# Graph network on one core: edge features summed by one-hot products from plain transfers, and the dot products of a Möbius scan taken five tiles at a time

### What does this kernel compute?

```python
# layer 2: every node takes its messages one after the other (Moebius sums of x[src] and -x[dst])
def mobius_add(x, y):
    x2, y2, xy = sum(x * x), sum(y * y), sum(x * y)
    num = (1.0 + 2.0 * xy + y2) * x + (1.0 - x2) * y
    return num / maximum(1.0 + 2.0 * xy + x2 * y2, EPS)
messages = mobius_add(x[src], -x[dst])
def body(out, em):
    m, idx = em
    return out.at[idx].set(mobius_add(out[idx], m)), None
total, _ = scan(body, zeros, (messages, dst))
...
# layer 4: the features of a node's edges are summed
agg = segment_sum(edge_attr, dst, num_segments=N)
h = relu(concatenate([x, agg]) @ W1 + b1)
```

### Which lines change?

Three things are done. First, each dot product of the scan becomes one multiplication over five tiles and one reduction over their result, both on VectorE, the second waiting for the first. Second, the coefficients are regrouped: `m_tab` holds (square − 1)·valid in the place of `valid`, and three of the small operations of a rank go. Third, `reads`, the feature gathers and their masks go; in their place the sums are formed for blocks of 32 nodes in the original order: SyncE loads 640 consecutive edges for each of 100 blocks by plain transfers, one-hot matrices made on VectorE during the second neighbour sum say which node an edge belongs to, and TensorE multiplies them. Code for blocks of more than 640 edges is added (`LongBlocks`), and it runs only if there are such. The sums are written to memory and gathered in degree order in later stages.

```diff
@@ edges of a block, in the stage that prepares windows @@
+                    pool.indirect_dma_start(block_ends[:], None, flat(ends_tab),
+                                            bass.IndirectOffsetOnAxis(ap=at_col[:, 0:1], axis=0)).then_inc(blocks_in, 16)
...
+                    dve.wait_ge(blocks_in, 16)
+                    part_blocks(s, dve, block_ends[:], block_local[:])
+                    dve.sem_inc(parted, 1)
...
+                    dve.wait_ge(laid, 2)
+                    keep_blocks(s, dve, block_ps, attr_col)
@@ one-hot matrices, in the second neighbour sum @@
+        def block_hots(s, dve, t, hots_of):
+            of = attr_col[:, :, t * QT:t * QT + QT].rearrange("p c q -> p q c").unsqueeze(3).to_broadcast([P, QT, CHUNKS, BLK])
+            s.go(dve.tensor_tensor(hots_of[:, t], iota_w[:].unsqueeze(1).unsqueeze(1).to_broadcast([P, QT, CHUNKS, BLK]), of,
+                                   ALU.is_equal))
...
                             step(s, dve, order[i], layer, sum_ps[:, i % 2, :], freed, updated)
+                            if layer == 1:
+                                block_hots(s, dve, order[i], hot16)
@@ the scan: SyncE @@
+                        def load_attr(g, u, first):
+                            if g:
+                                sp.wait_ge(added, g)
+                            for q in range(g * G * QT, (g + 1) * G * QT):
+                                at = sp.value_load(block_at[0:1, q:q + 1], min_val=0, max_val=E - ROOM)
+                                sp.dma_start(attr_rows[:, q - g * G * QT],
+                                             edge_attr[bass.ds(at, ROOM)].rearrange("(c p) d -> p c d", p=P)
+                                             ).then_inc(attr_in, 16)
                         clear_last_stage(sp)
-                        load_slots(sp, slot_node, slot, slots_in, rows_in, marker)
+                        load_slots(sp, slot_node, slot, slots_in, rows_in, marker, before=load_attr)
@@ the scan: GpSimd @@
-                            pool.wait_ge(offsets, u + 1)
-                            pool.wait_ge(added, u + 1)
-                            pool.sem_inc(marker, 1)
-                            for k in range(n):
-                                pool.indirect_dma_start(attr[k][:].rearrange("p r d -> p (r d)"), None, flat(edge_attr),
-                                                        bass.IndirectOffsetOnAxis(ap=offs[:, k:k + 1], axis=0)
-                                                        ).then_inc(attr_in[k], 16)
@@ the scan: TensorE @@
-                                for r in range(RB):
-                                    mm = pe.matmul(acc[:, g % 2, k * P:(k + 1) * P], ident[:], attr[k][:, r, :],
-                                                   start=False, stop=False, skip_group_check=True)
+                                for m in range(QT):
+                                    for c in range(CHUNKS):
+                                        mm = pe.matmul(acc[m * BLK:(m + 1) * BLK, g % 2, k * P:(k + 1) * P],
+                                                       hot32[:, k, m, c, :], attr_rows[:, k * QT + m, c, :],
+                                                       start=c == 0, stop=c == CHUNKS - 1)
@@ the scan: ScalarE @@
+                            act.activation(hot32[:], hot16[:, g * G:(g + 1) * G], ACT.Copy).then_inc(hots_in, 1)
...
-                                for k in mask_after.get(q, ()):
...
-                                        for r in range(RB):
-                                            a = act.activation(attr[k][:, r, :], attr[k][:, r, :], ACT.Copy,
-                                                               scale=val[:, k, r:r + 1])
@@ the scan: VectorE, dots @@
-                            for k in range(n):
-                                dotted[q % 2] = s.go(dve.tensor_tensor_reduce(
-                                    junk[:, k, :], rows[q][:, k, 0:D], X[:, g * G + k, :], 1.0, 0.0,
-                                    ALU.mult, ALU.add, sdd[q % 2][:, 1, k:k + 1]))
+                            s.link(TT(prod[q % 2][:, 0:n, :], rows[q][:, 0:n, 0:D], X[:, g * G:g * G + n, :], ALU.mult))
+                            dotted[q % 2] = s.go(dve.tensor_reduce(sdd[q % 2][:, 1, 0:n], prod[q % 2][:, 0:n, :], AX.X,
+                                                                   ALU.add))
@@ message @@
-                            s.go(TS(nn[i][:, 1, :], s2, -1.0, None, ALU.add))
...
-                            t = s.go(TT(den[i][:, 0, :], den[i][:, 0, :], valid, ALU.mult))
-                            yield
-                            s.need(t)
-                            t = s.go(TT(mix[i][:, 2:4, :], nn[i][:], each(den[i][:, 0, :], 2), ALU.mult))
+                            s.go(TT(al, nn[i][:, 0, :], den[i][:, 0, :], ALU.mult))
+                            t = s.go(TT(be, less, den[i][:, 0, :], ALU.mult))
@@ add_message @@
-                            for k in range(n):
-                                s.go(dve.tensor_tensor_reduce(junk[:, G + k, :], R[:, k, 0:D], O[:, g * G + k, :], 1.0, 0.0,
-                                                              ALU.mult, ALU.add, sums[:, g, 1, k:k + 1]))
+                            t = s.go(TT(junk[:, 0:n, :], R[:, 0:n, 0:D], O[:, g * G:g * G + n, :], ALU.mult))
+                            next(side, None)
+                            s.need(t)
+                            t = s.go(dve.tensor_reduce(sums[:, g, 1, 0:n], junk[:, 0:n, :], AX.X, ALU.add))
...
-                            t = s.go(TT(dn[:], p3[:, 0, :], p3[:, 1, :], ALU.add))
-                            next(side, None)
-                            s.need(t)
-                            xy = quad[:, 1, :]
-                            t = s.go(TT(xy, dn[:], p3[:, 2, :], ALU.add))
+                            xy = quad[:, 1, :]
+                            t = s.go(dve.tensor_reduce(xy, p3[:].rearrange("p a k -> p k a"), AX.X, ALU.add))
...
-                        def reads(g, u):
...
-                                add_message(g, u, n, q, side if q else both(side, reads(g, u)),
+                                add_message(g, u, n, q, message(g, u, q + 1),
@@ later stages @@
+                    sp.dma_start(attr_tab.rearrange("(t p) d -> p t d", p=P), ATT[:]).then_inc(attr_out, 16)
...
+                            for t in range(NTILE):
+                                pool.indirect_dma_start(ATT[:, t, :], None, attr_tab,
+                                                        bass.IndirectOffsetOnAxis(ap=node[:, t, 2:3], axis=0)
+                                                        ).then_inc(attr_turned, 16)
```

More of the change, by code:

```diff
@@ L30 @@
 EPW = 256
+CHUNKS = 5
+ROOM = CHUNKS * 128
 PACK = 4096
@@ L601, in build_program @@
             edge_ps = psum("edge_ps", [P, NWINB, 512], c1)
-            parted, laid, own = (sem(n, c1) for n in ("parted", "laid", "own"))
-            fetched = gather_sem("fetched")
+            block_ps = psum("block_ps", [P, 2, 512], c1)
+            block_ends = sb("block_ends", [NBLK, ROOM], I32, c1)
+            block_local = sb("block_local", [NBLK, ROOM], F32, c1)
+            at_col = sb("at_col", [NBLK, 1], I32, c1)
+            parted, laid, own, placed_at = (sem(n, c1) for n in ("parted", "laid", "own", "placed_at"))
+            fetched, blocks_in = gather_sem("fetched"), gather_sem("blocks_in")
             with nc.Block() as block:
@@ L1093, in sweep @@
                 if before:
-                    before(g, (16 * G) * fb[g] + 16 * lone + 16 * G if g else 16 * G)
+                    before(g, nc.s_assert_within(fb[g] + lone, 0, unit_hi[NGRP] - 1) if g else 0,
+                           (16 * G) * fb[g] + 16 * lone + 16 * G if g else 16 * G)
                 with eng.Fori(fb[g], fb[g + 1]) as w:
@@ L1106, in sweep, with load_slots @@
                     after(g, fb[g + 1] + lone)
-        def load_slots(sp, lists, slot, slots_in, rows_in, marker, units=None, first=0):
+        def load_slots(sp, lists, slot, slots_in, rows_in, marker, units=None, first=0, before=None):
             def load(u, q):
@@ L1123, in load_slots @@
             if units is None:
-                sweep(sp, body)
+                sweep(sp, body, before=before)
                 units = bounds(sp, UB + NGRP, 1, [NGRP], [unit_hi[NGRP]])[0]
@@ L1173, in build_program @@
                 rows, slot, slots_in, rows_in, rows_free, marker = pass_memory(c2, MW)
-                junk = sb("junk", [P, 2 * G, D], F32, c2)
+                junk = sb("junk", [P, G, D], F32, c2)
+                prod = [sb(f"dot_prod{i}", [P, G, D], F32, c2) for i in range(2)]
                 us = sb("us", [P, G, D], F32, c2)
@@ L1255, in body @@
                                 a.then_inc(scaled, 1)
-                                for k in mask_after.get(q, ()):
-                                    if k < n:
-                                        act.wait_ge(attr_in[k], 16 * (w if k else u) + 16)
```

(133 more changed lines are left out.)

170 lines of the change are left out of this document (85 added, 85 removed).

### Where does the old version spend its time?

How to read it: one execution, slowest core, us unless ns; L and a number is a source line. 1 busy time by engine, 2 the same in 40 slices (tenths; PEclk the granted TensorE clock), 3 DMA queues, 4 the chain that set the end, 5 groups by cost and what they waited for, 6 DMA issues and landing times. The chain is left out here.

```text
span 2913.1 us, 30119 instructions
## 1 busy us (share of the span) xinstructions
PE 963.3 (33%) x4790; PEld 618.2 (21%) x4790; DVE 1992.8 (68%) x10681; ACT 585.9 (20%) x1524; POOL 1305.9 (45%) x1467
## 2 busy tenths in 40 slices
PE   1206888898601222223322221500000000036644
PEld 0102333455301221222322221300000000013324
DVE  7847989434526888899899989645554545456775
ACT  0412323100001332333333332011111111100002
POOL 2030111230075772777777770377577767700003
PEclk9856888899855555555556555855555555568977
DMA  1001111245322331333353360244444454554510
GB/s 37 0 2 50 69 69 68 104 169 176 112 38 56 83 88 28 81 84 87 79 78 79 83 86 7 107 114 117 76 118 118 108 106 119 111 122 153 173 58 26
DMA packets 160212, 250.60 MB, mean 86 GB/s; under 512 B 93843, under 2 KB 111962, under 8 KB 160108
## 3 DMA queue, kind: packets, MB, share of 16 engines
q0 software_dynamic: 55072, 116.41, 19.5%
q1 hardware_dynamic: 79468, 93.74, 10.3%
q10 hardware_dynamic: 25568, 39.33, 3.8%
HBM read 179.03 MB, written 70.37 MB: 86 GB/s over the span
## 5 line engine op out<-in xcount | busy, mean ns | idle before, releaser
L1138 POOL DMA_INDIRECT rows<-m_tab,slot x502 | 483.1, 962 | 215.8 <-issue 207.7
L1138 POOL DMA_INDIRECT pair<-t_tab,slot x492 | 479.5, 975 | 186.7 <-issue 140.7
L1240 PE MATMUL acc<-attr,ident 128*128 128x128 f32 x984 | 231.7, 425 | 628.7 <-ACT attr L1261 628.7
L642 PE MATMUL sum_ps<-split,adj 128*128 128x384 bf16 x1875 | 344.9, 350 | 21.9 <-DVEq L653 12.0
L1240 PEld LDWEIGHTS acc<-attr,ident 128*128 128x128 f32 x984 | 210.1, 322 | 650.0 <-ACT attr L1261 650.0
L1253 ACT ACTIVATE us<-O,ab 128x128 f32<-128x128 f32 x492 | 155.7, 390 | 564.5 <-DVEq L1384 564.5
L1166 PE MATMUL acc<-zeros,ident 128*128 128x512 f32 x30 | 23.6, 883 | 714.2 <-issue 714.2
L642 PEld LDWEIGHTS sum_ps<-split,adj 128*128 128x128 bf16 x1875 | 196.1, 105 | 167.7 <-issue 60.9
L1776 DVE COPY small<-pair 128x40 f32<-128x40 f32 (+1 forms) x54 | 10.5, 195 | 297.4 <-DMA pair<-t_tab,slot 293.5
L871 DVE TENSOR_SCALAR key_hot<-iota_k,edge_col 128x275 bf16<-128x275 f16 x600 | 181.3, 302 | 0.0
L661 POOL CAST split<-X 128x128 bf16<-128x128 f32 x50 | 20.0, 400 | 341.6 <-DVEq L654 341.6
(11 more groups left out here) (352 smaller groups left out, 2720.5 us busy)
## 6 DMA issues: line engine op xcount, KB each, us to landing
adj<-adj_tab SPq DMA_DIRECT2D x42, 800.0 KB, 4.3
kept_rows<-keep ACTq DMA_DIRECT2D x50, 640.0 KB
kept<-kept_rows SPq DMA_DIRECT2D x48, 640.0 KB
adj_tab<-adj SPq DMA_DIRECT2D x25, 800.0 KB, 3.3
rows<-m_tab,slot POOLq DMA_INDIRECT x502
pair<-t_tab,slot POOLq DMA_INDIRECT x492, 2.6
kept_scores<-small ACTq DMA_DIRECT2D x50, 40.0 KB
attr<-in_edge_attr_dram,offs POOLq DMA_INDIRECT x123, 3.7
```

Source lines behind the costliest of these rows:

```text
L642: mm = pe.matmul(out, lhs[:, h, :], split[:, h].rearrange("p a d -> p (a d)"), start=h == 0, stop=h == NTILE - 1)
L1138: pool.indirect_dma_start(rows[q][:, k, :], None, table, bass.IndirectOffsetOnAxis(ap=slot[q][:, k:k + 1], axis=0)).then_inc(rows_in[q], 16)
L1240: mm = pe.matmul(acc[:, g % 2, k * P:(k + 1) * P], ident[:], attr[k][:, r, :], start=False, stop=False, skip_group_check=True)
```

### What were the times without the change?

| | us |
|---|---|
| time, median of 3 runs (2909.15 to 2914.11) | 2911.88 |
| the profiled execution's own time | 2914.89 |
| its span in the profile | 2913.1 |
| VectorE busy in the whole span | 1992.8 (68%) |
| GpSimd busy in the whole span | 1305.9 (45%) |
| TensorE busy in the whole span | 963.3 (33%) |
| the scan, 896 to 1765 us of the span | 869.0 |
| in the scan: VectorE busy | 766.46, 6693 operations |
| in the scan: GpSimd busy | 602.14, 625 operations |
| in the scan: ScalarE busy | 303.49, 990 operations |
| in the scan: TensorE busy | 239.57, 1000 operations |
| in the scan: busy share of the DMA engines | 0.37, 77 GB/s |
| 500 to 800 us (neighbour sums, layers 1 and 2 of 0 to 2): TensorE and VectorE busy | 252.37 and 140.75 |

### What happened to the run time?

Slower: a run takes 1.2% more time than it did.

| | before | after |
|---|---|---|
| time, median, us | 2912.99 (2909.15 to 2915.0, 4 runs) | 2947.18 (2946.23 to 2951.07, 4 runs) |
| ratio to before, 95% interval | | 1.0121 (1.0104 to 1.0139) |
| span of the profiled execution, us | 2913.1 | 2946.3 |
| VectorE busy in the span, us | 1992.8 | 2059.4 |
| GpSimd busy in the span, us | 1305.9 | 1230.6 |

The kernel became 34 us slower. Almost all of it is in the scan: from its first gather to its last operation it took 866.8 us and now takes 897.6. Ahead of it 3.1 us came in, and what follows it is as long as before (1150.3 and 1149.6 us).

The account below looks back on a forecast made before the run. VectorE's work per rank was taken to set the scan's length, GpSimd close behind. −20 −19 −34 +106 +5 +15 +10 = +63 us, or 2975 us, taken as 2968 since shorter chains may fill better; range 2915 to 3010.

Parts of the forecast that it names:

- VectorE sets the length of the scan: In the scan of 869 us VectorE is busy for 766, so its work per rank sets the length; GpSimd is close behind.
- The way it could have ended on the other side: Scan: GpSimd's 31 us a unit set the pace, dropped small operations save double, lists not late: about 2890 us; faster: 0.11.
- The new products, +106 us and +5 at group starts: Scan, VectorE: each product takes 0.55 us more, twice a rank: 106 us in 96 ranks, about 5 where groups start.
- Five gathers fewer, −20 us: Scan, GpSimd: five gathers fewer a unit win 20 of the 27.9 us that VectorE waits for gathered rows.
- `reads` and three small operations, −19 and −34 us: Scan, VectorE: `reads` gone saves 0.8 us in 24 units, 19 us; three operations and a wait 0.35 a rank, 34 us.
- The slot lists come late behind the block loads, +15 us: Scan: 6.5 MB of loads ahead of each group delay the next unit's lists on their queue; 15 us waiting in five groups.
- Preparing the blocks, +10 us: Ahead of the scan: preparing the blocks adds about 10 us.
- The one-hot matrices cost nothing: 25 operations of about 0.8 us fall where TensorE sets the pace, and cost nothing.

### Why the prediction came near, and which steps were off

**The main cause.** The kernel became 34 us slower because each of the two dot products of a rank in the scan, five fused multiply-and-reduce operations of 128 elements, became a multiplication and a dependent reduction of 640 elements. With the fused operations put back alone, the changed kernel takes 2855.38 us instead of 2947.18; so the products cost 92 us, and the rest of the change gains 57 (2855.38 against 2912.79 before). The measured 34 us is the difference of the two. (GpSimd gathers the rows of source nodes; VectorE forms the coefficients, the products and the sums. A rank is the next edge of each node, in most of the scan for five tiles of 128 nodes at once; a unit is four ranks.)

**VectorE sets the length of the scan: right.** It was said that VectorE leads and GpSimd is close behind. Without its five feature gathers a unit of the kernel before took 31.2 us instead of 31.7 in group 1, and 31.5 instead of 33.2 in group 4. The way it could have ended on the other side, GpSimd's 31 us a unit as the pace and small operations worth twice as much, did not come about: GpSimd held a unit back by 0.5 to 1.7 us, and the small operations were worth about what was counted.

**The new products, +106 us and +5 at group starts: right in kind, too large.** The step that was off is its 0.55 us for either product. That with `X` costs 0.53 us more (1.59 against 1.06 us to the next operation), but that with `O` only 0.43 (1.83 against 1.40). The old chain of the `O` product waited, after the last fused operation, for one more small multiplication (`tmp`, S2·y2) before the next step; the new one waits for the reduction, and the small operation runs beside it. Put back one at a time the products gave 48 and 40 us.

It was also not counted that longer work on VectorE takes the place of its waits. In the kernel before with the new products alone it cost 71 us and not 92, and the 18.9 us that VectorE had waited for rows in the units fell to 0.4.

An operation of 128 elements starts 0.21 us after the one ahead of it, and the operation behind a reduction of 640 starts 0.74 us after it (1409.06 to 1409.80). The same follows from the Trainium skill: "Vector Engine (DVE) Microarchitecture Reference", section "5.2 Measured stream behaviour on trn2", gives 1.0417 ns for each element of a partition and about 75 ns for each instruction, once they overlap: an estimate of 0.208 us for 128 elements and 0.742 us for 640. This trace agrees with both. By these estimates five fused operations are 1.04 us and two of 640 elements 1.48: five fixed costs become two, but the 640 elements are streamed a second time. The wait of the second for the first adds 0.1 us (0.85 us to its start instead of 0.74).

**Five gathers fewer, −20 us: right.** At first sight the waits for rows fell by only 9 us, from 27.9 to 18.6. But 9.0 of the 27.9 were for the first two ranks of the scan, whose rows are gathered ahead of the first edge features. The other 18.9 us are gone: the 3.45 us of waiting left at the start of group 1 come from the block loads and vanish when the loads of groups 1 to 4 are left out.

**`reads` and three small operations, −19 and −34 us: right for the ranks of five tiles.** The changed kernel with fused products shows it against the kernel before. Between the first and last rank of each of the groups 1 to 4 it took 486.4 us in all instead of 542.4; of these 56 us, 14.3 are shorter waits for rows (18.9 and 4.6). In the five-tile units of group 0, where neither waits for rows in the units, it took 11.9 us less. That makes about 54 us, an estimate, where 53 had been counted. The one-tile units of group 0 gained another 6.1, which had not been counted. No run parts `reads`, the three operations, and the two dependent steps that go with them.

**The slot lists come late behind the block loads, +15 us: too large.** With the loads of four groups left out the time fell by 2 us, and 3.5 us went at the start of group 1. At the start of the scan the loads of group 0 take the DMA engines to 251 GB/s, and there the second rank's rows are ready 3.8 us later. In the traces of all three kernels without block loads they are ready 13.7 to 13.8 us after the first gather, in all five with them 16.8 to 17.6. So some 7 us can be put down to the loads, 3.8 of them by the place alone, as no run leaves out those of group 0. Late slot lists matter more where there is less slack: with fused products GpSimd waited 25.6 us for them, 5.2 in the changed kernel.

**Not in the prediction: the order at the start.** The changed kernel forms the first rank's coefficients behind both products with `X`. Before, they filled the wait for the second rank's rows. With fused products the changed kernel needs 4.7 us from the second rank's rows to the first operation behind the first product with `O`, where it was 2.1: 2.5 us at the start of the scan.

**Preparing the blocks, +10 us: 3 to 5.** The scan's first gather came at 899.1 instead of 896.0 us. In the other traces it came at 891.2 and 891.8 us without that preparation and at 894.7 to 899.3 with it; the means differ by 5.1 us.

**The one-hot matrices cost nothing: right.** Their 25 operations of 0.83 us lie between 560.7 and 658 us, and the last of the neighbour sums ends at the same distance from the first (both 2.5 us later than before).

The forecast had +111 for the products and −48 for all the rest, +63 as its sum and +56 as its figure; measured were +92 and −57. The mechanism held, and both halves came near, so the figure did not come near by luck. Nearly all that was off made it too high: the products (111 counted, 92 measured), the late lists (15 counted, some 7), the preparation (10 counted, 3 to 5) and the one-tile units (nothing counted, 6 gained). In the other direction went the order at the start (nothing counted, 2.5 us). By the traces the −57 us of the changed kernel with fused products are −60 for the small operations (what the other terms leave), −14 for waits, +3 ahead of the scan, +6 at its start, +4 where the groups 1 to 4 start and +4 behind the scan. The last was not looked into.

### What carries over to other kernels?

Price a fused operation by the distance from its start to the next start in the timeline, not by its duration: five that last 0.29 us each cost 1.06 us together, less than two of 0.82 that depend on each other. When a change bundles parts, price and run each alone; here a gain of 57 us was buried under a loss of 92. Before waits are counted as a gain or a loss, look where each of them lies: 9 us of the 27.9 stood ahead of the first gather that was taken out, and in a kernel with 18.9 us of waits the same products cost 21 us less.

### What did the runs show of the hardware?

- Fused multiply-and-reduce operations of 128x128 f32 on VectorE overlap: they last 0.288 us on average, each with an accumulator read of 0.08 us, and start 0.21 us apart. A 128x640 f32 multiplication lasts 0.82 us, and the reduction that waits for it starts 0.85 us after it (1408.21 to 1409.06).
- Beside plain loads of 320 KB in rows of 512 bytes, 20 in a row from one queue, the DMA engines moved 251 GB/s in the 30 us from 896 at a share of 0.97. The rows of the first rank, gathered beside them, were ready 10.8 us after the first gather instead of 7.6. No run left these loads out.
- In the kernel before without its feature gathers, the loop of one group took 34.7 to 39.5 us from unit to unit against 31.2 in the group ahead of it, with 24 packets of the instruction queue where the kernel before had 5. The cause was not tested.
